# Attention and block layer on one core: turning the second normed x through memory and VectorE's 32x32 blocks

## The diff under test

The second normed x of batches 0 to 5 goes through memory: one request writes its rows, four read them back into the buffer that the first normed x also uses, and VectorE turns them in two halves of 256 rows. ScalarE and VectorE then make the high and low parts per half of the rows, from SBUF. The rows of w_block are loaded in an order that suits the blocks. The block product h moves from quad 5 to quad 6, v 0 from quad 6 to quad 5. Batch 6 keeps the turn by TensorE, with w_block copied once more in its plain order (last_wb), and h of batch 6 stays in quad 5; batch 7 has its own code. The statistics and the norm are done in two halves, the load of x and the write of the output move in SyncE's list, and VectorE's list is reordered around the counting of the ranks.

```diff
     (("sc", 0, -1), ("xt", 0, -1), ("qk", 1, 1), ("xt", 1, -1)),
+    (("v", 0, 1),),
     (("h", 0, -1), ("h", 1, -1)),
-    (("v", 0, 1),),
     (("v", 1, 1),),
 )
 MISC_BANKS = 3
+
+LAST_QUAD = {"h": 5}
 JOB_LIST = [(quad, *job) for quad, jobs in enumerate(QUAD_JOBS) for job in jobs]
-EARLY_JOBS = [(quad, kind, i, m % MISC_BANKS, off) for m, (quad, kind, i, off) in enumerate(JOB_LIST)]
+OWN_BANK = {("v", 0): 1, ("h", 0): 2, ("h", 1): 0, ("v", 1): 1}
+EARLY_JOBS = [(quad, kind, i, OWN_BANK.get((kind, i), m % MISC_BANKS), off)
+              for m, (quad, kind, i, off) in enumerate(JOB_LIST)]
 BANK = {(kind, i): bank for _, kind, i, bank, _ in EARLY_JOBS}
...
-JOBS = [job for job in EARLY_JOBS if job[1] != "nt"]
+JOBS = [job for job in EARLY_JOBS if job[1] not in ("nt", "xt")]
...
     if step == LAST:
-        return [(quad, k, i, LAST_XT if (k, i) == ("xt", 1) else bank, off) for quad, k, i, bank, off in JOBS if off == -1]
+        return [(LAST_QUAD.get(k, quad), k, i, LAST_XT if (k, i) == ("xt", 1) else bank, off)
+                for quad, k, i, bank, off in EARLY_JOBS if off == -1]
     if step == LAST - 1:
 
-        return JOBS + [(QUADS - 1, k, i, bank, 1) for _, k, i, bank, _ in early]
+        second = [(5 + m, k, i, bank, 1) for m, (_, k, i, bank, _) in enumerate(early)]
+        return sorted(second + JOBS, key=lambda job: job[0])
...
+        last_wb = xn_b[:, :, :].rearrange("p s w -> p (s w)").bitcast(F32R).rearrange("p (a c o) -> p a c o", a=2, c=HC)
...
+            def weights_in_halves():
+
+                sp.wait_ge(rows_turned, nth(LAST - 2, 2, 1))
+                sp.wait_ge(weight_lo, READY_WEIGHTS["h"])
+                for c in range(HC):
+                    for q in range(P // BLOCK):
+                        g = 2 * c + q // 2
+                        sp.dma_start(last_wb[q * BLOCK:(q + 1) * BLOCK, :, c, :].bitcast(F32),
+                                     wb[g * BLOCK:(g + 1) * BLOCK, :, q % 2, :].bitcast(F32)).then_inc(last_wb_in, 16)
+
+            def rows_to_memory(value):
+
+                sp.wait_ge(ln2_done, value["normed2"])
+                sp.dma_start(xn2_d.rearrange("(t p) h -> p t h", p=P), xn2[:, :, :]).then_inc(rows_out, 16)
+
+            def rows_from_memory(value):
+
+                sp.wait_ge(rows_out, value["rows_out"])
+                sp.wait_ge(blocks_turned, value["turned"])
+                by_row = xn2_d.rearrange("(s j) h -> j s h", j=BLOCK)
+                for g in range(P // BLOCK):
+                    width = HC * BLOCK
+                    sp.dma_start(xn_b[g * BLOCK:(g + 1) * BLOCK, :, :],
+                                 by_row[:, :, g * width:(g + 1) * width]).then_inc(rows_in, 16)
...
+                if on[2] and not first_batch and not on[-1]:
                     sp.wait_ge(ln1_done, value["normed"])
                     load_x(b + 2)
-                if on[1] and not first_batch:
+                if on[1] and on[-1]:
+                    rows_to_memory(value)
+                    spill(value, 0)
+                    rows_from_memory(value)
+                    spill(value, 1)
+                    if on[2]:
+                        sp.wait_ge(ln1_done, value["normed"])
+                        load_x(b + 2)
+                    stack(value, 0)
+                elif on[1] and not first_batch:
...
                 elif kind == "h" and is_last(b):
 
+                    if i == 0:
+                        pe.wait_ge(last_wb_in, 16 * S // P * HC)
                     for c in range(HC):
                         if i == 0:
                             pe.wait_ge(taken["xt"], nth(m, 2, c))
@@ -610,12 +673,11 @@
                             t = 2 * i + s
                             for n, (l, r) in enumerate(PASSES):
                                 mm = nc.tensor.matmul(ps[:, s * H:(s + 1) * H], xn2_t[:, l, c, t * P:(t + 1) * P],
-                                                      wb[:, r, c, :], start=c == 0 and s == 0 and n == 0,
+                                                      last_wb[:, r, c, :], start=c == 0 and s == 0 and n == 0,
                                                       stop=c == HC - 1 and n == len(PASSES) - 1,
                                                       skip_group_check=True)
                 elif kind == "h":
-                    if i == 0:
-                        pe.wait_ge(taken["xt"], nth(m, 2, 1))
+                    pe.wait_ge(taken["xt"], nth(m, 2, i))
...
+            def hi_rows(b, i):
+
+                act.wait_ge(rows_turned, nth(b, 2, i))
+                nc.scalar.copy(xn2_t[:, 0, :, i * Q:(i + 1) * Q].rearrange("p c (s j) -> p c s j", j=BLOCK),
+                               xn_c[:, i * BLOCKS // 2:(i + 1) * BLOCKS // 2, :, :].rearrange("p s c j -> p c s j")
+                               ).then_inc(hi["xt"], 1)
...
-                        if not is_last(b) and r == 6 and on[-1]:
+                        if not is_last(b) and r == QUADS - 1 and on[-1]:
                             gate(b - 1, 0)
+                        if not is_last(b) and r in (5, 6) and on[-1]:
+                            hi_rows(b - 1, r - 5)
...
+            def turn_rows(b, i):
+
+                dve.wait_ge(rows_in, nth(b, 64, 63))
+                dve.wait_ge(hi["nt"], nth(b + 2, 2, 1))
+                own = slice(i * BLOCKS // 2, (i + 1) * BLOCKS // 2)
+                nc.vector.transpose(xn_c[:, own, :, :].rearrange("p s c j -> p (s c j)"),
+                                    xn_b[:, own, :].rearrange("p s w -> p (s w)")).then_inc(rows_turned, 1)
+
+            def lo_rows(b, i):
+
+                dve.wait_ge(hi["xt"], nth(b, 2, i))
+                own = slice(i * Q, (i + 1) * Q)
+                blocks = xn_c[:, i * BLOCKS // 2:(i + 1) * BLOCKS // 2, :, :].rearrange("p s c j -> p c s j")
+                nc.vector.tensor_tensor(xn2_t[:, 1, :, own].rearrange("p c (s j) -> p c s j", j=BLOCK), blocks,
+                                        xn2_t[:, 0, :, own].bitcast(F32).rearrange("p c (s j) -> p c s j", j=BLOCK),
+                                        ALU.subtract).then_inc(taken["xt"], 1)
...
             def stats_2(b, i):
+
+                own = slice(2 * i, 2 * i + 2)
                 residual(b, i)
                 dve.wait_ge(taken["y"], nth(b, 2, i))
-                op = chunk_stats(x1, stats2, (2 * i, 2 * i + 1))
-                if i == 1:
-                    op.then_inc(stats2_done, 1)
-                    row_stats(b, stats2, mv2, mean2, ve2, stats2_done)
-
-            def norm_2(b):
-
-
-
-                row_norm(b, x1, mean2, rstd2, rstd2_done, xn2, ln2_done)
+                chunk_stats(x1, stats2, (2 * i, 2 * i + 1)).then_inc(stats2_done, 1)
+                dve.wait_ge(stats2_done, nth(b, 8, 4 * i))
...
+            def norm_2(b, i):
+                dve.wait_ge(rstd2_done, nth(b, 2, i))
+                for t in (2 * i, 2 * i + 1):
+                    op = nc.vector.tensor_scalar(xn2[:, t, :], x1[:, t, :], mean2[:, t:t + 1], rstd2[:, t:t + 1],
+                                                 ALU.subtract, ALU.mult)
+                op.then_inc(ln2_done, 1)
...
                     normalise(b, 0)
                 if turning:
                     lo_blocks(b + 1, 0)
+                if on[-1]:
+                    norm_2(b - 1, 0)
                 if turning:
                     lo_blocks(b + 1, 1)
                 if on[-1]:
@@ -1531,7 +1636,7 @@
                     lo_part("nt", b + 1, 0, xn_t)
                     lo_part("nt", b + 1, 1, xn_t)
                 if on[-1]:
-                    norm_2(b - 1)
+                    norm_2(b - 1, 1)
                     router(b - 1)
                 if on[1]:
                     split_rest(b + 1, 0)
@@ -1540,7 +1645,7 @@
                 if on[0]:
                     normalise(b, 1)
                 if on[-1]:
-                    lo_part("xt", b - 1, 0, xn2_t)
+                    turn_rows(b - 1, 0)
                 if on[1]:
                     split_rest(b + 1, 1)
                 if first:
@@ -1555,33 +1660,39 @@
                     stats_1(1)
                     split_rest(0, 3)
                 if on[-1]:
-                    lo_part("xt", b - 1, 1, xn2_t)
-                if on[-1]:
                     count_higher(b - 1, range(TC))
                     choose(b - 1)
+                    lo_rows(b - 1, 0)
+                    turn_rows(b - 1, 1)
+                if isinstance(b, int) and b == LAST - 1:
+                    split_rest(b + 1, 2)
+                if on[1]:
+                    take_values(b + 1, 0)
+                if on[0] and not on[-1]:
+                    normalise(b, 2)
+                if isinstance(b, int) and b == 0:
+                    split_rest(b + 1, 2)
+                if on[-1]:
+                    lo_rows(b - 1, 1)
+                if on[-1]:
+                    normalise(b, 2)
+                if isinstance(b, int) and b == LAST - 1:
+                    split_rest(b + 1, 3)
```

(115 more changed lines are left out.)

22 lines of the change are left out of this document (12 added, 10 removed).

## The program it belongs to

```python
x = L0_attn_x                                   # (8, 512, 256)
n = layernorm(x)
q, k, v = n @ Wq.T, n @ Wk.T, n @ Wv.T          # 16 heads of 16
w = sigmoid(q @ k.T * 16 ** -0.5)               # per head, 512 x 512
w = w / (w.sum(-1) + 1e-6)
x = x + (w @ v) @ Wo.T
n2 = layernorm(x)                               # "the second normed x"
score = n2 @ w_router                           # 512 per batch
# the 384 rows of the highest score get gelu(n2 @ w_block), the others keep n2
x = x + where(row in top 384, gelu_tanh(n2 @ w_block), n2)
```

## The kernel as it stood

| | before |
|---|---|
| median of 3 runs | 375.75 us |
| the profiled execution | 375.79 us, span 374.0 us |
| TensorE matmul busy | 361.2 us (97%) |
| ScalarE busy | 314.5 us (84%) |
| VectorE busy | 285.2 us (76%) |
| GpSimd busy | 88.7 us (24%) |
| DMA moved | 61.27 MB, mean 164 GB/s |
| mean granted TensorE clock | 0.998 |
| chain that ended last | PE 85%, DVE 7%, ACT 3% |

### One profiled run, no edit

The page is one execution under the profiler, slowest core; times in us unless marked ns, Lnnn a source line. Parts: engine busy times, 40 slices in busy tenths (PEclk is TensorE's granted clock), DMA queues, the critical chain, the costliest instruction groups (busy, mean ns, idle before and its releaser), DMA issues.

```text
span 374.0 us, 7919 instructions
## 1 busy us (share of the span) xinstructions
PE 361.2 (97%) x2680; PEld 205.2 (55%) x2680; DVE 285.2 (76%) x877; ACT 314.5 (84%) x393; POOL 88.7 (24%) x86
## 2 busy tenths in 40 slices
PE   7999999999999999999999999999999999999982
PEld 7754454545554465546555465446545566557672
DVE  5974345689957998579958898579967895579897
ACT  4578988989889998889888998889989997898871
POOL 4010011012711063111810054110820144010234
PEclk9999999999999999999999999999999999999999
DMA  6479385795958775695848786596948576830011
GB/s 213 166 199 176 115 202 131 223 204 156 202 193 183 188 168 174 202 191 172 212 147 206 169 192 192 175 181 184 194 155 221 129 176 176 215 56 4 1 58 56
DMA packets 44072, 61.27 MB, mean 164 GB/s; under 512 B 15952, under 2 KB 29136, under 8 KB 44048
## 3 DMA queue, kind: packets, MB, share of 16 engines
q1 hardware_dynamic: 44048, 60.96, 64.6%
HBM read 36.83 MB, written 24.12 MB: 163 GB/s over the span
## 4 chain that ended last, share of the span: by engine, by line
PE 85%; DVE 7%; ACT 3%; DMA 1%; issue 1%; SPq 0%; POOL 0%; DVEq 0%; ACTq 0%
PE ps_m L518 29%; PE ps_o L660 27%; PE ps_s L637 19%; PE ps_o L709 4%; PE ps_s L687 3%; ACT pr L884 2%; PE ps_m L503 2%; DMA pr<-in_L_attn_Wk 1%; PE ps_m L602 1%; DVE split L1184 1%; PE ps_m L612 1%; DVE qk_st L1195 1%; DVE higher L1397 1%; PE ps_m L722 0%; DVE xn L1378 0%
## 5 line engine op out<-in xcount | busy, mean ns | idle before, releaser
L884 ACT ACTIVATE pr<-ps_s 128x1024 f32<-128x1024 f32 x256 | 248.9, 1029 | 32.4 <-PE ps_s L637 27.4
L660 PE MATMUL ps_o<-pr,v_x 128*32 128x512 f32 x896 | 107.9, 598 | 0.2 <-DVE v_in L1237 0.2
L637 PE MATMUL ps_s<-qk_st 48*128 48x512 f32 x448 | 84.4, 451 | 0.8 <-ACT pr L884 0.6
L637 PEld LDWEIGHTS ps_s<-qk_st 48*128 48x128 f32 x448 | 36.7, 184 | 63.2 <-ACT pr L884 48.2
L660 PEld LDWEIGHTS ps_o<-pr,v_x 128*32 128x32 f32 x896 | 23.3, 109 | 49.4 <-issue 48.2
L1636 POOL TENSOR_TENSOR att_t<-att,att_t 128x512 fp32r<-128x512 f32 x13 | 16.7, 1288 | 128.1 <-ACT att_t L877 128.1
L1631 POOL TENSOR_TENSOR rstd<-ve,minus_half 128x4 f32<-128x4 f32 x14 | 14.2, 1014 | 120.0 <-DVE ve L1064 120.0
L1167 DVE TENSOR_TENSOR split<-ps_m,split 128x512 fp32r<-128x512 f32 x32 | 22.0, 687 | 17.4 <-ACT split L870 17.4
L1209 DVE STREAM_TRANSPOSE o_x<-ps_o 128x512 f32<-128x512 f32 x28 | 20.0, 714 | 10.7 <-PE ps_o L660 10.7
L518 PE MATMUL ps_m<-wv,xn_t 128*128 128x256 f32 x192 | 26.9, 289 | 0.0
L518 PEld LDWEIGHTS ps_m<-wv,xn_t 128*128 128x128 f32 x192 | 23.6, 188 | 5.7 <-issue 5.7
(11 more groups left out here) (142 smaller groups left out, 497.9 us busy)
## 6 DMA issues: line engine op xcount, KB each, us to landing
qk_st<-qk_parts SPq DMA_DIRECT2D x62, 256.0 KB, 4.7
qk_parts<-split SPq DMA_DIRECT2D x28, 512.0 KB, 3.4
qk_st<-qk_parts SPq DMA_DIRECT2D x62, 128.0 KB, 5.9
out<-y_out SPq DMA_DIRECT2D x15, 256.0 KB, 3.1
x_in<-in_L_attn_x SPq DMA_DIRECT2D x7, 512.0 KB, 8.8
x<-in_L_attn_x SPq DMA_DIRECT2D x7, 512.0 KB, 3.8
xn_blocks<-xn SPq DMA_DIRECT2D x6, 512.0 KB, 2.6
xn_b<-xn_blocks SPq DMA_DIRECT2D x24, 128.0 KB, 3.4
```

The source lines that it names most:

```text
L637: mm = nc.tensor.matmul(ps_s[:, n % 2, tile * S:(tile + 1) * S], k_st[rows, pair, kc * P:(kc + 1) * P], q_st[rows, pair, :], start=True, s ...
L660: mm = nc.tensor.matmul(ps_o[j * VW:(j + 1) * VW, :], v_x[:, kc, GROUP * g + j, :], pr[:, p, kk, j, :], start=kc == 0, stop=kc == TC - 1)
L884: nc.scalar.activation(pr[:, r % 2, kk, 2 * pair:2 * pair + 2, :].rearrange("p j q -> p (j q)"), ps_s[:, n % 2, :], ACT.Sigmoid, scale=SCA ...
```

## A guess before measuring

TensorE was taken to bound the kernel. A delay of 3.9 us a batch, 2.8 net after part comes back, over six batches gave about 17 us more: 392.5 us, between 379 and 401.

## On the chip

Run time went up by 9.3%.

The changed kernel takes 410.99 us (median of 4 runs, 409.68 to 411.22) against 375.74 us before: ratio 1.093, 95% interval [1.091, 1.096]. That is 35.3 us more, 5.9 us for each of the six batches that were changed. Its profiled execution took 411.22 us.

The account below looks back on a forecast made before the run.

Parts of the forecast that it names:

- the direction: Whole kernel: slower, with chance 0.80; faster 0.18, within 0.2% 0.02.
- the chain: Before the block product: rows through memory, first turn, split subtraction, counting and choosing, low part; ready at 224.1 us.
- the time given back: Quads after the block product: TensorE's delay leaves transfers and VectorE ahead, cutting 3.9 us a batch to 2.8 net.
- the transposes are worth 0.95 us a batch: Second normed x on TensorE, batches 0 to 5: removing its transposes would save 5.7 us if all else stayed hidden.
- The rows turned 8.3 us after they were normed: Trip through memory: taken from the first normed x; rows normed at 208.0 us would be turned from about 216.3.
- The first low part was to end 7.8 us after the first turn begins: VectorE's list: turn 0.65, split subtraction 0.7, counting and choosing 5.8, low part 0.65 us, ending at 224.1.
- The second was to follow 2.1 us later: VectorE, second half of the block product: another turn, taking of values and low part, ending at 226.2 us.
- TensorE was to wait some 4.3 us at the first half of the block product: TensorE reaches the moved block product at 219.8 us, but its low part is ready only at 224.1.
- Quad 7 was to start 3.9 us later: After the block product's second half: quad 7 starts at 227.7 us instead of 223.84, a loss per batch.
- part comes back ... I take 2.8 us net: Next quads: transfers and VectorE get ahead, counting may run quicker, so 3.9 us a batch becomes 2.8.
- TensorE has no idle time to recover this from: TensorE, whole kernel: no idle time to absorb the loss, put at about 17 us over six batches.
- The strongest way to the other side: Block product: rows return and counting ends before TensorE arrives, gaining 5.7 us, giving 370 us; faster had chance 0.18.

## Looking back

### Why the prediction was wrong: the direction and the chain held, the time given back did not

The main cause of the measured outcome is a wait for VectorE's chain. With the transposes off TensorE, the block product depends on rows that go to memory and back (9.0 us), and on VectorE's list, which in the changed kernel has the turn, 5.6 us of counting and choosing, and the low part in this order. With the wait for the rows taken away and all else kept, the kernel took 383.8 us instead of 411.0, against 376.4 for the kernel before beside it. With the trip kept and the counting moved ahead of the turn (and one copy of ScalarE's behind its sigmoids) it took 390.4 us; with ScalarE's copies alone moved, 408.5.

Point by point:

- TensorE bounds the kernel before and the transposes are worth 0.95 us a batch: so it was in the trace before, where TensorE is busy for all 42.61 us of a batch. The 48 transposes are gone from the changed kernel.
- The rows turned 8.3 us after they were normed: 9.0 us measured (225.59 to 234.58). The first low part was to end 7.8 us after the first turn begins: 7.4 us measured (234.58 to 241.94). The second was to follow 2.1 us later: 2.8 us measured (244.75), as it took 1.50 us beside GpSimd where the first took 0.68.
- TensorE was to wait some 4.3 us at the first half of the block product. The chain was right, the place was not. TensorE was stopped earlier, at the scores, by ScalarE's high copies, which wait for VectorE's turn and have sigmoids behind them (12.5 us of waiting for sigmoids in all, 4.0 at the block product). With the copies behind the sigmoids TensorE waited at the block product, 13.7 us in all, and the kernel took 408.5 us. ScalarE's part was not in the prediction.
- Quad 7 was to start 3.9 us later at the same work: the three quads before it took 21.6 us instead of 17.2, so 4.4 us. The slow matmuls and ScalarE's stop are inside this figure.
- The step that failed is the last term, "part comes back ... I take 2.8 us net": 1.1 us of the 3.9 were to be given back in the quads behind. A part did come back, since the rows are normed 0.46 us after quad 4 begins where it was 1.37, but that is inside the 4.4. The quads behind cost more and not less: from the start of quad 7 to the next quad 4 it took 26.7 us (246.72 to 273.42) where it was 25.4 (223.84 to 249.24), 1.3 us more. So it is 5.7 us a batch in place of 2.8, and six times the difference, 17.4 us, is nearly all of the 18.5 between 392.5 and 411.0 us. The delay itself was missed by 0.5 us a batch (4.4 for 3.9), the time given back by 2.4 (1.3 lost for 1.1 gained).
- Where the 1.3 us went: VectorE's work in a batch grew from 34.7 to 39.2 us, and only 1.4 of that are the two turns. TensorE waits 0.9 us here (up to 1.1 in other steps) at the query projection of the next batch for the last step of the gelu, which VectorE reaches late. When the banks were swapped in the kernel without the wait for the rows, that wait vanished and 1.2 us of waiting for ScalarE took its place, at 385.3 against 383.8 us (ratios 1.027 and 1.021, with overlapping intervals). ScalarE was then itself waiting for VectorE, which had stood idle for only 0.8 of the 18.4 us before. So VectorE's pace sets these quads in both runs; how much of it is added work and how much the order of its list was not measured.
- "TensorE has no idle time to recover this from" held. That TensorE would also run slowly behind the stop was not foreseen. It adds nothing to the time as long as VectorE's chain is there: with nine products that nobody reads put into the stop the mean granted clock rose from 0.965 to 0.994, and the kernel took 412.9 us. In the changed kernel itself, the one step whose stop was not followed by slow matmuls took 48.5 us like the step before it.
- The strongest way to the other side was that the rows come back and the counting ends in time, which would have given 370 us. The kernel without the wait for the rows is close to that, and even it took 383.8 us: TensorE still waited for VectorE, 0.8 us a batch at the second half of the block product and 1.1 us at the query projection.

### What to carry to other kernels

Before work is moved off a saturated engine, add up the whole chain that replaces it, trips and list positions included, against the moment at which the engine needs the result; here a saving of 0.95 us stood against a lateness of over 4. An operation whose result is not needed yet (the counting) belongs into the wait for a transfer, not behind it: the move was worth 18 to 21 us. And do not credit a stalled pipeline with giving time back unless the engine behind it has slack in each of the next stages; its added work comes first, and with it the operations that take longer beside another engine.

### What the runs showed of the hardware

VectorE's operations on SBUF and GpSimd's held each other up. GpSimd's timeline of the changed kernel:

```profile
241.43 1.41 POOL L1759 TENSOR_TENSOR base<-xn,passed 128x512 f32<-128x512 f32 x1 [1.79 <-DVE passed L1379]
242.92 1.28 POOL L1763 TENSOR_TENSOR base<-base,x 128x512 f32<-128x512 f32 x1
244.16 1.49 POOL L1759 TENSOR_TENSOR base<-xn,passed 128x512 f32<-128x512 f32 x1
...
251.77 1.28 POOL L1776 TENSOR_TENSOR y_out<-base,h_out 128x512 f32<-128x512 f32 x1
```

The first low part of VectorE started at 241.26, before GpSimd's base product (241.43), and took 0.68 us; the base product took 1.41 where it took 1.04 in the kernel before (220.32). The second low part, of the same shape, started at 243.25, behind GpSimd's sum (242.92 to 244.20), and took 1.50 us: it ended 0.55 us after that sum. The second base product started at 244.16, behind this low part, and took 1.49. The four operations of the norm of the first x took 2.34 us beside GpSimd's output sum (251.77), and 1.38 in the kernel before, where GpSimd was idle beside them. VectorE's 39.2 us a batch hold these longer operations.

The Trainium skill, page "SBUF — State Buffer", section "Who interferes with whom", says that a VectorE instruction with two SBUF inputs contends with a GpSimd instruction that reads SBUF, and that issue order decides who blocks. The trace agrees on both counts, with the 0.68 us of the low part that started first and the 1.50 us of the one that started second: the new low part reads both its inputs from SBUF, while the old one read one from PSUM.

A stop of TensorE was often, but not always, followed by the lower clock. In the step shown, a stop of 1.72 us was followed by some 7 us of it (granted 0.62, then 0.50), in which 16 products took 3.64 us and not 1.92. Stops of 3.14, 1.56 and 1.59 us in the three steps before were followed by slow products too (3.64, 3.50 and 3.21 us), but the stop of 2.18 us one step later was not: granted 1.00, 1.92 us. So the length of the stop alone does not tell, and no run here shows what does. No slice of the profile page of the kernel before shows a lower clock, and TensorE does not stand still there between batches.
